# Identity products on TensorE in the pauses at the seams of a twelve-stage transformer kernel

## The edit

A helper multiplies the 128x128 identity by itself n times, in float32, into the first 128 columns of a PSUM bank that nothing else holds at that point. It signals nobody, and nobody reads what it writes. It is called at 24 places of TensorE's list. Over the kernel it comes to 154 products on each core: 32 in and around the first attention, 37 at the ends of the two ffn1 blocks, 7 in the expert step that follows, 30 in att2, 29 in the block that joins the second ffn2, the first ffn3 and the opening of att3, and 19 in att1. Two waits come with them: ahead of the 32 products behind the second ffn1 (for the last products of that block to have been read) and ahead of the 4 products in the joined block (a wait that stood some lines further down before). Nothing else is changed. Lines of context are cut.

```diff
+def idle_products(pe, g, dst, n):
...
+    for _ in range(n):
+        pe.matmul(dst[:, 0:P], g["c"]("ident"), g["c"]("ident"), start=True, stop=True)
@@ -1032,10 +1038,13 @@
                         strip_queries(pe, g, 0, w, fold_b[w % 2]).then_inc(sq_ps.sem, 1)
+                    idle_products(pe, g, misc, 5)
                 if side is not None:
...
                     shared_pair(pe, g, 0)
+                    pe.wait_ge(y_kept.sem, y_kept.at(1, 4))
+                    idle_products(pe, g, g["bank"][6], 32)
@@ -1199,6 +1208,7 @@
                 way.turn_weights(pe, 0)
+                idle_products(pe, g, gb[1], 3)
                 for n in range(len(items)):
@@ -1216,6 +1226,7 @@
                 down(LAST1)
+                idle_products(pe, g, gb[0], 4)
@@ -1337,7 +1348,7 @@
         s = {n: Signal(nc, pre + n, 2 if n == "exped" else 1) for n in names}
-        turned, qk_b, v_b, probT_b, out_b = g["bank"][0:5]
+        turned, qk_b, v_b, probT_b, out_b, free_b = g["bank"][0:6]
         score_b = g["bank"][6:8]
@@ -1469,6 +1480,7 @@
                     if t + 2 < NB:
+                        idle_products(pe, g, free_b, (3, 6)[t])
                         pe.wait_ge(s["xT_ready"].sem, s["xT_ready"].at(t + 1, 1))
@@ -1480,6 +1492,7 @@
                         project(t + 2)
+                    idle_products(pe, g, free_b, 2)
                     pe.wait_ge(s["v_ready"].sem, s["v_ready"].at(t, 1))
@@ -1495,11 +1508,13 @@
                 turn_tokens(pe, g, ln, turned, s["xT_ps"], 1)
+                idle_products(pe, g, free_b, 3)
                 scores(0)
...
                 shared_pair(pe, g, 0)
+                idle_products(pe, g, probT_b, 10)
@@ -1861,6 +1876,8 @@
                         last.then_inc(probT_ps.sem, 1)
+                        if n == NB * UNITS - 2 and two == 0:
+                            idle_products(pe, g, bank[2], 3)
@@ -1944,6 +1961,7 @@
                 first[1].product(pe, 1)
+                idle_products(pe, g, rq_b[0], 18)
                 tokens(0)
@@ -1957,9 +1975,13 @@
                         weigh_values(NB - 1, a, e)
+                idle_products(pe, g, bank[2], 2)
                 to_tokens(NB - 1)
+                idle_products(pe, g, bank[2], 3)
                 to_features(NB - 1)
+                idle_products(pe, g, bank[2], 1)
                 outputs(NB - 1)
+                idle_products(pe, g, bank[2], 5)
@@ -2378,15 +2400,19 @@
                 way.turn_weights(pe, 0)
+                idle_products(pe, g, gate_b[1], 3)
                 for n in range(len(items)):
...
                         down(n - 2)
+                        pe.wait_ge(share_ready.sem, shares[-1])
+                        idle_products(pe, g, share_b[0], 4)
                         swap(pe, 0)
...
                         project(pe, 1)
-                        pe.wait_ge(share_ready.sem, shares[-1])
+                        idle_products(pe, g, share_b[0], 15)
                         turn_next(pe, g, norms[3], share_b[1], plain_ps)
+                        idle_products(pe, g, share_b[0], 2)
                     if n >= 1:
@@ -2414,6 +2440,7 @@
                 denominators(pe, 0, 1)
+                idle_products(pe, g, share_b[0], 5)
@@ -2915,8 +2942,12 @@
                         n = t * B + b
+                        if n == 0:
+                            idle_products(pe, g, q_b[0], 3)
                         if b < B - 1:
                             scores(n + 1)
+                        if n in (1, 2):
+                            idle_products(pe, g, q_b[0], 2 * n)
                         if n >= 1:
@@ -2941,6 +2972,8 @@
                             side.tensor(pe, ln, 2 * b + 1)
+                        if n == 0:
+                            idle_products(pe, g, q_b[0], 5)
                         if b > 0 or t == 0:
@@ -2948,8 +2981,10 @@
                 weigh(BLOCKS - 1)
+                idle_products(pe, g, q_b[0], 2)
                 for k in range(N):
                     outputs(NB - 1, k)
+                idle_products(pe, g, q_b[0], 3)
...
 def laid_out(inputs):
```

## The computation

```python
x = x + 0.5 * ffn0(layernorm(x))    # 128x128 product, scale, bias, clip to +-100
x = x + att0(layernorm(x))          # 16 heads of 8, relative positions
x = x + 0.5 * ffn0(layernorm(x))
x = x + 0.5 * ffn1(layernorm(x))    # 8 experts, the best one per token
x = x + att1(layernorm(x))          # 16 heads of 64, windows of 5 x 16 keys, heads mixed
x = x + 0.5 * ffn1(layernorm(x))
x = x + 0.5 * ffn2(layernorm(x))    # 16 gated experts, two per token, and a shared one
x = x + att2(layernorm(x))          # one head of 128
x = x + 0.5 * ffn2(layernorm(x))
x = x + 0.5 * ffn3(layernorm(x))    # gated, 384 wide
x = x + att3(layernorm(x))          # 16 heads of 8, quotient of two score products
x = x + 0.5 * ffn3(layernorm(x))
```

## The kernel as it stood

| | before |
|---|---|
| median of 3 runs | 695.89 us (695.48 to 698.71) |
| the profiled execution | 695.08 us |
| span of its slowest core (core 3) | 693.2 us |
| spans of the eight cores | 688.4 to 693.2 us |
| TensorE (matmuls) busy | 596.4 us, 86% of the span |
| VectorE busy | 449.4 us, 65% |
| ScalarE busy | 294.0 us, 42% |
| GpSimd busy | 224.5 us, 32% |

### Profiler output for the unedited kernel

One profiled execution on the slowest core, in us unless ns is written; L12 is line 12 of the kernel. 1 busy time (PEld: TensorE's weight loads), 2 busy tenths in 40 slices (PEclk: granted clock), 3 DMA queues, 4 the chain that ended last, 5 costly groups with the idle time before them and its releaser, 6 DMA issues. The chain is left out here.

```text
span 693.2 us, 13692 instructions; the slowest of 8 cores (688.4 to 693.2 us)
## 1 busy us (share of the span) xinstructions
PE 596.4 (86%) x5368; PEld 411.4 (59%) x5368; DVE 449.4 (65%) x1056; ACT 294.0 (42%) x614; POOL 224.5 (32%) x198
## 2 busy tenths in 40 slices
PE   3799999987978999888689987799996797998887
PEld 2576767766866878778545555545553444554445
DVE  5676757744943535454968644658664689889965
ACT  1276565632435353430223323223334666758531
POOL 1233053001111112110323420043325378797650
PEclk9899999979999999999879998789998789999999
DMA  6900000001000000000000000000001333233101
GB/s 178 284 9 2 2 1 2 2 1 46 1 2 2 2 2 2 2 1 2 0 1 0 1 0 1 0 1 0 1 1 52 122 98 111 91 100 116 46 0 31
DMA packets 16223, 22.88 MB, mean 33 GB/s; under 512 B 1776, under 2 KB 12400, under 8 KB 16032
## 3 DMA queue, kind: packets, MB, share of 16 engines
q1 hardware_dynamic: 14320, 21.09, 10.0%
q10 hardware_dynamic: 1840, 0.92, 0.5%
HBM read 18.33 MB, written 3.67 MB: 32 GB/s over the span
## 5 line engine op out<-in xcount | busy, mean ns | idle before, releaser
L2493 POOL TENSOR_TENSOR att_w_fix<-att_miss,att_w 128x512 f32<-128x512 f32 x48 | 65.8, 1385 | 25.8 <-DVE att_w L2450 25.8
L1759 ACT ACTIVATE att_prob<-bank,att_low 128x256 f32<-128x256 f32 x128 | 50.1, 475 | 14.4 <-DVE att_low L1609 11.5
L1609 DVE TENSOR_REDUCE att_low<-bank 128x4 f32<-128x1024 f32 x32 | 39.2, 1223 | 23.8 <-PE bank L1848 23.8
L2169 PE MATMUL bank<-att_q_rows,att_k_rows 72*128 72x256 bf16 x256 | 38.9, 283 | 15.4 <-DVE att_miss L2439 9.8
L2771 POOL TENSOR_TENSOR att_moved<-att_masked,att_low 128x392 f32<-128x392 f32 x16 | 13.5, 841 | 100.7 <-DVE att_low L2702 100.7
L2169 PEld LDWEIGHTS bank<-att_q_rows,att_k_rows 72*128 72x128 bf16 x256 | 21.9, 99 | 36.7 <-issue 14.0
L1842 PE MATMUL bank<-att_k,att_q_heads 64*64 64x256 f32 x512 | 40.2, 389 | 1.4 <-DVE att_q_steps L1567 0.7
L2136 ACT ACTIVATE att_inv<-bank 128x512 f32<-128x512 f32 x64 | 34.8, 597 | 12.5 <-PE bank L2169 12.5
L2307 ACT ACTIVATE att_th<-bank 128x512 f32<-128x512 f32 x24 | 14.3, 596 | 60.7 <-PE bank L2378 53.8
L2140 ACT ACTIVATE att_inv<-att_inv 128x512 f32<-128x512 f32 x64 | 37.0, 636 | 0.0
L1862 PE MATMUL bank<-const,att_prob 128*128 128x128 f32 x256 | 36.0, 284 | 1.0 <-DVE att_probT L1603 1.0
(11 more groups left out here) (416 smaller groups left out, 1409.1 us busy)
## 6 DMA issues: line engine op xcount, KB each, us to landing
att_q_rows<-parts_dram SPq DMA_DIRECT2D x48, 96.0 KB
att_k_rows<-parts_dram SPq DMA_DIRECT2D x48, 96.0 KB
parts_dram<-att_parts SPq DMA_DIRECT2D x7, 384.0 KB, 2.6
wqkv<-in_L_attn_w_qkv_dram SPq DMA_DIRECT2D x1, 1536.0 KB, 10.9
const<-in_const_dram SPq DMA_DIRECT2D x1, 588.0 KB, 5.4
wd<-in_L_ffn_Wd_dram SPq DMA_DIRECT2D x1, 576.0 KB, 8.4
ffn_raw_int<-in_ffn_w_dram SPq DMA_DIRECT2D x1, 576.0 KB, 4.0
x_all<-in_L_attn_x_dram ACTq DMA_DIRECT2D x2, 256.0 KB, 5.1
```

The costliest lines, as they stand in the source:

```text
L1609: dve.tensor_reduce(low[:, u % 2, :], unit_b[u % 2].rearrange("p half two c -> p (half two) c"), AX.X, ALU.max, negate=True).then_inc(low_ ...
L1759: last = act.activation(prob[:, u % 2, two, half, :], unit_b[u % 2][:, half, two, :], ACT.Exp, bias=low[:, u % 2, 2 * half + two:2 * half ...
L2169: last = pe.matmul(banks[e][:, j * S:(j + 1) * S], k_rows[:, kind, 2 * p + e, j * P:(j + 1) * P], q_rows[:, kind, 2 * p + e, :], start=Tru ...
L2493: pool.tensor_tensor(flat(w_fix[:, place % 4]), miss[:, n % 4, :], flat(w[:, n % 6]), ALU.mult).then_inc(w_pool.sem, 1)
```

## Timing with the edit

Slower: a run takes 3.0% more time than it did.

The changed kernel takes 719.5 us (median; 718.74 to 724.09), the kernel before took 697.3 us beside it. The ratio is 1.0296, with a 95% interval of 1.0256 to 1.0337: 3% slower, on the far side of the forecast.

The account below looks back on a forecast made before the run. TensorE, busy for most of the span, was slowed by its lower clock behind pauses, with a VectorE, ScalarE and GpSimd chain setting the time around seams. Gains of 9 and 6 us, less 3, gave 12: 684 us, range 676 to 693.

Parts of the forecast that it names:

- if the clock holds everywhere: Condition on the 15 us gain: about three larger seams give 9 us together, about five give 1 to 1.5 us each.
- the pauses can be filled, and the clock then stays at the full level: At the seams: 154 products, nearly 38 us of TensorE work mostly inside pauses, may keep the clock from falling.
- the widest case: Pause of 8.80 us before the turned weights: 32 products, some 8 us, nearly fill it; records behind take 1.92 or 1.02 us.
- eight seams give 15 us, less 3 for thin fillings, so 12 us: Some eight seams with products: 9 us plus 6 us, less 3 us for too-empty pauses and products that overrun them.
- the way to the other side: Pauses too thin, clock falls, half the products delay work by up to 0.4 us each: about 701 us; slower, chance 0.06.

## Afterwards

### Why the prediction was wrong

**The main cause, and the step that failed.** The prediction's sum rested on the step that TensorE gets its full clock where a filled pause keeps the clock from falling: 15 us "if the clock holds everywhere". It knew two levels of TensorE's clock, 0.50 behind a pause and 1.00 otherwise, and put what full-clock work may bring on at nothing. There is a third level. Where TensorE was kept at full clock through the pause ahead of a dense stretch, the clock granted fell to 0.81 and stayed there for about 159 us. The 18 products ahead of the first attention did this on all eight cores, from about 25 to 184 us, and the first product behind that attention came 21.2 us later (177.9 us instead of 156.7 on one core). Put into the kernel before alone, these 18 gave a ratio of 1.0284, nearly the whole 1.0296 of the change; taken out of the changed kernel they brought it from 719.5 to 701.5 us.

**The rest of the loss.** The 21 products (4, 15 and 2) in the seam ahead of ffn3's gated products did the same to one or more pairs of cores from about 530 to 551 us on, through the last attention. In the changed kernel that cost one pair 12 us. With the 18 gone it happened in nine executions of ten (by the mean clocks) and held the kernel at 699 to 703 us, where the tenth took 689.73. Put into the kernel before alone, the 21 gave a median of 704.71 us beside 699.06, and the late stretch in six executions of ten. With both groups gone the kernel takes 691.06 us against 699.06 (0.9896).

**The held clock, and not the filler's work by itself.** This was tried ahead of the first attention, in one execution each. 18 products of zeros by zeros at the same place gave 0.81 and 718.47 us as well. The same 18 identity products ahead of TensorE's first work, with the pause left empty, gave 1.00 in the whole first attention and 700.33 us. What the runs leave open is what at full clock sets the level off: the projections with real data that used to run at 0.50 (the 16 of them in 4.82 us before and 3.62 us in the changed kernel), or the unbroken run of full-clock work on all cores that reaches them. Both changed together in each run, and no run parted them. For the late seam the same cause is taken over from the first by its likeness and was not tried with zeros. The traces point to the work itself: every late fall to 0.81 came while an ffn3 with its gated products (128x128 by 128x512, float32) ran at full clock, 4.3 to 5.8 us behind the first of them in 20 cases of 22. Ten of the 20 are in the first ffn3, where the fillers had kept the clock up. The other ten are in the last ffn3, which has no filler ahead of it in any of these kernels and starts at full clock unless 0.81 already stands: one pair of cores fell there with only the 18, with the zeros and with the early filler, two pairs with neither group, and cores 6 and 7 of the kernel before 14 us behind the start. That is a likeness and no proof, as other cores did the same work at 1.00 throughout. In the last ffn3 it costs little, as the kernel ends within 20 us.

**Step: the pauses can be filled, and the clock then stays at the full level.** Right in its first half: the fall to 0.50 was avoided at most places. Wrong in its second where the clock went to 0.81. In the widest case, ahead of the turned weights in the seam behind the second ffn1, both halves came true. The pause of 8.80 us came down to 1.69, and the first pair of records of the expert products behind it from 1.92 to 1.02 us. The Trainium skill, "TensorE: Matmul & The Clock Gate", section "Part 1: The HAM clock gate", says that the throttled clock is the default and that activity releases it; the trace agrees as far as the step between 0.50 and 1.00 goes.

**Step: eight seams give 15 us, less 3 for thin fillings, so 12 us.** Too high. With the fillings of all seams but the two harmful ones (115 products) the gain is 8.0 us (699.06 to 691.06). The mean clock rose from 0.944 to 0.967 on a typical core, that is by an estimate from this mean some 32 us less at the low level (2 x 0.023 x 690), and a quarter of that came back as time. That much of the low-clock work stood beside chains of VectorE that did not get shorter is a likely reason; it was not read seam by seam. Neither was how much single seams gave.

**Step: the way to the other side.** It said that the clock would fall all the same and that products would hold up real work at 0.4 us each, for 701 us. Neither made the loss. Its own terms do not give 701 us either: half of the 154 products at up to 0.4 us each are up to 31 us, which would be about 727 us. The side was foreseen with a chance of 0.06, and by another mechanism.

**What could have been read beforehand.** The level stood in the trace of the kernel before, on cores 6 and 7: 0.81 from 682 us on, for 4 to 5 us, at the end of the last ffn3. On core 3, whose stretches are the ones shown, nothing stood at 0.81. The Trainium skill, "TensorE: Matmul & The Clock Gate", section "Seeing it yourself", tells of a peak-current limiter: once three cores of a die run dense matmuls it takes the whole die to 13/16 of full clock, for as long as the load lasts. The level agrees: 13/16 is 0.81. Two things do not, and the runs decide. The kernel before ran its first attention, busy 7.00 us of 7, on all eight cores at 1.00, so a busy TensorE on all cores does not set it off by itself here. (The largest group of products there works on 64x64 tiles and the ones behind which the clock fell on 128x128; whether that is the difference was not tried.) And late in the changed kernel it took pairs of cores, with cores 0 and 1 at 0.81 and cores 2 and 3 of the same die at 1.00. Whole dies may fall too: with only the 18 added, three executions of six had all four cores of one die at mean clocks of 0.81 to 0.86, and no trace of those was kept.

### What to carry to other kernels

A pause that lets TensorE's clock fall can be cheaper than one that keeps it up: here the pause ahead of the first attention, filled, let that attention begin 1.0 us sooner (26.38 us instead of 27.42) and end 21 us later. Put fillers in one seam at a time, and read the granted clock of every core for the whole stretch behind each of them, not only for the work right behind the pause. Read it in the kernel before too, on every core, and look for a level that is neither 0.50 nor 1.00. Leaving out the two harmful groups gave 1.0%, where all of them together lost 3.0%.

### What the runs showed that was not expected

- The long stretches at 0.81 last equally long wherever they begin. In the changed kernel it stood from 25 to 184 us on all cores and from 551 to 710 us on cores 0 and 1; without the 18 products from 530 to 689 us on core 2; with only the 21 from about 535 to 694 us on core 0: 159 us each time. They do not end when the load does: the seam behind the first attention, 161 to 182 us in the changed kernel, still stood at 0.81 with pauses in it. It is no rule without exception: on core 6 of the kernel before the level went back to 1.00 after 4.9 us, when TensorE's last products were done.
- Pauses still take the clock from 0.81 to 0.50, and it then comes back to 0.81 and not to 1.00 (core 1 of the changed kernel: 0.50 from 564 to 573 us, 0.81 from 574 us).
- At 0.81 the first attention took 131.8 us from its first to its last score product (26.4 to 158.2) and 111.1 us at 1.00 (27.4 to 138.5), which is 19% more and less than the 23% by which each cycle is longer. With the seam behind it, up to the first product of ffn1, it is 17% (151.6 us against 129.3).
- In the late stretch of the traces, and by the mean clocks of the other executions compared, the level took cores in pairs, 0 and 1, 2 and 3, 4 and 5, 6 and 7, and other pairs from one execution to the next.
